# A graph attention kernel on one core: 128-partition transfers, normalisation on ScalarE, eight PSUM banks, later source gathers

### What does this kernel compute?

```python
def gat_conv(x, edge_index, edge_attr, W, a_src, a_dst, We, a_edge, b):
    src, dst = (edge_index[0], edge_index[1])
    n = x.shape[0]
    xs = x @ W
    al_s = xs @ a_src
    al_d = xs @ a_dst
    al_e = edge_attr @ We @ a_edge
    a = al_s[src] + al_d[dst] + al_e
    a = jnp.where(a > 0, a, 0.2 * a)
    m = jax.ops.segment_max(a, dst, num_segments=n)
    e = jnp.exp(a - m[dst])
    s = jax.ops.segment_sum(e, dst, num_segments=n)
    w = e / (s[dst] + 1e-16)
    out = jax.ops.segment_sum(w[:, None] * xs[src], dst, num_segments=n)
    return out + x + b
...
out = jnp.where(is_var, ov, jnp.where(is_red, orr, oi))
return jax.nn.relu(out)
...
x = _layernorm(x + _L0_gnn_ref(x, edge_index, edge_attr_16, node_type_3, ...))
```

### Which lines change?

Buffers and DRAM tensors that had 125 partitions (`xs_rows`, `y_rows`, `hot_rows`, `src_idx`, `dlocT`) get 128. The three rows of types (`first_rows`) and the three of biases become the last three rows of `hot_rows` and of `yb`. GpSimd gathers 24 groups as before, and the other 43 only once `v_red` has come to 92 of the 98 node groups. In the last stage the products use eight PSUM banks instead of four, so that ScalarE presets up to seven groups ahead instead of three; VectorE's six of 16 normalisations go to ScalarE. The load of the edge attributes moves behind the copy of the types, and the steps that use it start three node groups later. The index tables follow from the eight banks.

```diff
@@ -79,6 +79,7 @@
     CODES = 6
+    AHEAD = 24
     XZ = 6
@@ -86,11 +87,10 @@
     local_rows = nc.dram_tensor("local_rows", (PAD_STEPS, EP), bf16).ap()
-    first_rows = nc.dram_tensor("first_rows", (T, PAD_STEPS, P), f8).ap()
     code_rows = nc.dram_tensor("code_rows", (TILES, EP), bf16).ap()
-    xs_rows = nc.dram_tensor("xs_rows", (EP, TILES, C), fp32).ap()
-    y_rows = nc.dram_tensor("y_rows", (EP, TILES, C), fp32).ap()
-    hot_rows = nc.dram_tensor("hot_rows", (EP, RUN, P), f8).ap()
+    xs_rows = nc.dram_tensor("xs_rows", (P, TILES, C), fp32).ap()
+    y_rows = nc.dram_tensor("y_rows", (P, TILES, C), fp32).ap()
+    hot_rows = nc.dram_tensor("hot_rows", (P, PAD_STEPS, P), f8).ap()
     w_rows = nc.dram_tensor("w_rows", (TILES, EP), fp32).ap()
@@ -136,7 +136,7 @@
         dL = sb("dL", [LANES, LE], i32)
-        src_idx = sb("src_idx", [EP, TILES], i32)
+        src_idx = sb("src_idx", [P, TILES], i32)
         d4f = sb("d4f", [LANES, Q])
@@ -186,14 +186,14 @@
         xD = areaB[:, 0:ND * 8 * P].rearrange("p (k j c) -> p k j c", k=ND, j=8)
-        xs = areaB[0:EP, 0:XS * PAIR * C].rearrange("p (k n) -> p k n", k=XS)
+        xs = areaB[:, 0:XS * PAIR * C].rearrange("p (k n) -> p k n", k=XS)
         xm = areaB[:, 3072:3072 + 2 * T * G * EP].rearrange("p (a t n) -> p a t n", a=2, t=T)
-        yb = areaB[0:EP, 5376:5376 + YB * PAIR * C].rearrange("p (k j c) -> p k j c", k=YB, j=PAIR)
-        xg = areaB[0:EP, 8192:8192 + 4 * PAIR * C].rearrange("p (k j c) -> p k j c", k=4, j=PAIR)
+        yb = areaB[:, 5376:5376 + YB * PAIR * C].rearrange("p (k j c) -> p k j c", k=YB, j=PAIR)
+        xg = areaB[:, 8192:8192 + 4 * PAIR * C].rearrange("p (k j c) -> p k j c", k=4, j=PAIR)
         xz = areaB[:, :].rearrange("p (k j c) -> p k j c", k=XZ, j=16)
...
         areaC = sb("areaC", [P, 4 * YC * P + HB * 1024])
-        hotb = areaC[0:EP, 4 * YC * P:].bitcast(f8).rearrange("p (k n) -> p k n", k=HB)
+        hotb = areaC[:, 4 * YC * P:].bitcast(f8).rearrange("p (k n) -> p k n", k=HB)
         X_sum = areaC[0:EP, 0:TILES * 4]
@@ -404,11 +403,6 @@
                     loaded += 1
-                if g == 60:
-                    sp.wait_ge(v_first, T)
-                    for t in range(T):
-                        sp.dma_start(first_rows[t].rearrange("(i p) n -> p i n", p=P), first_s[t])\
-                            .then_inc(s_firstrows, 16)
@@ -434,6 +428,11 @@
+            for t in range(T):
+                sp.dma_start(yb[EP + t:EP + t + 1, :, :, :].rearrange("a k j c -> a (k j) c"),
+                             convs[t][5].rearrange("(a r c) -> a r c", a=1, r=1).to_broadcast([1, YB * PAIR, C]))\
+                    .then_inc(s_bias, 16)
             for c in range(XS):
@@ -442,10 +441,6 @@
                          lane_cols(7)[:, 0:LE // 2].bitcast(bf16)).then_inc(s_coderows, 16)
-            for t in range(T):
-                sp.dma_start(ysb[EP + t:EP + t + 1, :, :, :].rearrange("a k j c -> a (k j) c"),
-                             convs[t][5].rearrange("(a r c) -> a r c", a=1, r=1).to_broadcast([1, 4 * YC, C]))\
-                    .then_inc(s_bias, 16)
             for c in range(PAIRS):
@@ -454,6 +449,11 @@
+            sp.wait_ge(v_first, T)
+            for k in range(HB):
+                sp.wait_ge(s_hot[k], 16 * ((X_CHUNKS - k + HB - 1) // HB))
+            for t in range(T):
+                sp.dma_start(hot_rows[EP + t].rearrange("(i p) n -> p i n", p=P), first_s[t]).then_inc(s_firstrows, 16)
             sp.dma_start(tabN, tabs[SB:KINDS * SB, :].rearrange("(a k i) s -> a k (i s)", a=1, k=4)).then_inc(s_tabn_in, 16)
@@ -462,7 +462,7 @@
                 n = min(YC, TILES - YC * j)
-                sp.dma_start(ysb[0:EP, j % 4, 0:n, :], y_rows[:, YC * j:YC * j + n, :]).then_inc(s_yl[j % 4], 16)
+                sp.dma_start(ysb[:, j % 4, 0:n, :], y_rows[:, YC * j:YC * j + n, :]).then_inc(s_yl[j % 4], 16)
@@ -535,7 +537,11 @@
                 gather(a_idx, i, type_s[:, i, :], type_rows, s_type_g)
-            for h in range(8, PAIRS):
+            for h in range(8, AHEAD):
+                gather_group(h)
+            pool.wait_ge(v_red, NODE8 - 6)
+            for h in range(AHEAD, PAIRS):
                 gather_group(h)
@@ -543,14 +549,10 @@
                 k = c % HR
-                pool.dma_start(hotN[0:EP, k, :], hot_rows[:, c * HC:(c + 1) * HC, :].rearrange("p s n -> p (s n)"))\
+                pool.dma_start(hotN[:, k, :], hot_rows[:, c * HC:(c + 1) * HC, :].rearrange("p s n -> p (s n)"))\
                     .then_inc(s_hotn[k], 16)
-                pool.dma_start(hotN[EP:P, k, :], first_rows[:, c * HC:(c + 1) * HC, :].rearrange("t s n -> t (s n)"))\
-                    .then_inc(s_hotn[k], 16)
             pool.wait_ge(s_firstrows, 16 * T)
-            for k in range(HB):
-                pool.wait_ge(s_hot[k], 16 * ((X_CHUNKS - k + HB - 1) // HB))
             pool.wait_ge(s_wrows, 16)
@@ -562,7 +564,7 @@
                 if i % 2 == 0:
-                    pool.wait_ge(s_hotn[c % HR], 32 * (c // HR + 1))
+                    pool.wait_ge(s_hotn[c % HR], 16 * (c // HR + 1))
                 if s >= MR:
@@ -781,8 +783,12 @@
+            pe.wait_ge(a_wS, 3)
+            for k in range(4):
+                last = mm(bank(k), lhsT=zeros_b[:, 0:P], rhs=zeros_b[:, :], start=True, stop=True)
+            last.then_inc(p_bank, 1)
             pe.wait_ge(s_tabn_in, 16)
-            pe.wait_ge(s_bias, 16 * T)
             y_flat = ysb[:, :, :, :].rearrange("p k j c -> p (k j c)")
@@ -814,7 +820,6 @@
                     act.dma_start(col[:, t:t + 1], a.rearrange("(c a) -> c a", a=1)).then_inc(s_par, 16)
-            act.dma_start(attr[:, 0:LE * ED], edge_attr.rearrange("(p j) d -> p (j d)", j=LE)).then_inc(s_attr, 16)
@@ -823,28 +828,31 @@
+            act.dma_start(attr[:, 0:LE * ED], edge_attr.rearrange("(p j) d -> p (j d)", j=LE)).then_inc(s_attr, 16)
             for g in range(NODE8):
...
                 last.then_inc(a_red, 1)
-                if g < 16:
-                    j = g
+                if 3 <= g < 19:
+                    j = g - 3
                     act.wait_ge(p_attrT, j + 1)
...
                     copy(attrT[:, j % 2, :], bank(4 + j % 2)[:, 0:4 * LANES]).then_inc(a_attrT, 1)
-                if g in (5, 9, 13, 17):
-                    k = (g - 5) // 4
+                if g in (8, 12, 16, 20):
+                    k = (g - 8) // 4
                     act.wait_ge(p_attr, 4 * (k + 1))
...
                         .then_inc(a_attr, 1)
-                if g in (19, 20, 21):
-                    k = g - 19
+                if g in (22, 23, 24):
+                    k = g - 22
                     act.wait_ge(p_dl, k + 1)
+                    act.wait_ge(s_pad, 4)
                     n = 512 if k < 2 else 256
-                    copy(dlocT[:, 512 * k:512 * k + n], bank(4 + k % 2)[0:EP, 0:n]).then_inc(a_dl, 1)
+                    copy(dlocT[0:EP, 512 * k:512 * k + n], bank(4 + k % 2)[0:EP, 0:n]).then_inc(a_dl, 1)
                 if g == 50:
@@ -875,7 +884,7 @@
                 copy(als[:, h * G:h * G + n], got[:, :, C])
-                copy(yb[:, c % YB, (h % 2) * G:(h % 2) * G + n, :], got[:, :, 0:C]).then_inc(a_y, 1)
+                copy(yb[0:EP, c % YB, (h % 2) * G:(h % 2) * G + n, :], got[:, :, 0:C]).then_inc(a_y, 1)
                 if h % 2 == 1 or h == GROUPS - 1:
@@ -899,7 +908,6 @@
                 act.wait_ge(a_norm, c + 1)
-                act.wait_ge(v_norm, c + 1)
                 full = min(16, BLOCKS - 1 - 16 * c)
@@ -912,16 +920,16 @@
                     act.wait_ge(s_xl[c % XZ], 16 * (c // XZ + (2 if c == SUPER - 1 else 1)))
-                if g >= 4:
-                    act.wait_ge(v_z, g - 3)
-                copy(bank(4 + g % 4), xz[:, c % XZ, 4 * (g % 4):4 * (g % 4) + 4, :].rearrange("p j c -> p (j c)"))\
+                if g == 4:
+                    act.wait_ge(p_bank, 2)
+                if g >= 8:
+                    act.wait_ge(v_z, g - 7)
+                copy(bank((4 + g) % 8), xz[:, c % XZ, 4 * (g % 4):4 * (g % 4) + 4, :].rearrange("p j c -> p (j c)"))\
                     .then_inc(a_pre, 1)
...
                 nc.scalar.activation(std[:, c % 2, :], st[:, c % 2, :, 4], ACT.Sqrt, bias=eps[:, :]).then_inc(a_std, 1)
-            ACT_NORM = 10
@@ -929,7 +937,7 @@
                                                 bias=nbias[:, c % 2, j:j + 1], scale=rstd[:, c % 2, j:j + 1])
-                if hi == ACT_NORM:
+                if hi == 16:
                     last.then_inc(a_norm, 1)
@@ -945,17 +953,17 @@
             act.wait_ge(p_bank, 1)
-            for g in range(3):
+            for g in range(7):
                 preset(g)
...
                     g = 4 * c + u
-                    if g + 3 < NB // 4:
-                        preset(g + 3)
+                    if g + 7 < NB // 4:
+                        preset(g + 7)
                     if c and u == 0:
...
                     if c and u >= 1:
```

(51 more changed lines are left out.)

### What did one profiled run look like?

One profiled execution on the slowest core, in us unless ns is written; L12 is line 12 of the kernel. 1 busy time (PEld: TensorE's weight loads), 2 busy tenths in 40 slices (PEclk: granted clock), 3 DMA queues, 4 the chain that ended last, 5 costly groups with the idle time before them and its releaser, 6 DMA issues.

```text
span 1910.7 us, 24260 instructions
## 1 busy us (share of the span) xinstructions
PE 1090.3 (57%) x6835; PEld 969.9 (51%) x6837; DVE 1207.1 (63%) x2720; ACT 538.7 (28%) x1871; POOL 971.6 (51%) x813
## 2 busy tenths in 40 slices
PE   2567654555567555566677665264555565565654
PEld 1446432334457555566676664254544465564644
DVE  4755664666437444555666555166767777888988
ACT  1342332332001101111111111032445445555555
POOL 4388888888888888200000000665555554554552
PEclk9999999999999777777888777688888877778787
DMA  5799999997665555433333333566778777877773
GB/s 141 190 256 294 267 278 270 273 279 238 215 199 164 190 184 189 165 145 144 147 147 147 145 145 101 164 179 185 210 211 230 217 217 230 227 220 216 230 237 108
DMA packets 335799, 381.94 MB, mean 200 GB/s; under 512 B 49476, under 2 KB 262941, under 8 KB 335576
## 3 DMA queue, kind: packets, MB, share of 16 engines
q1 hardware_dynamic: 140685, 163.47, 27.5%
q10 hardware_dynamic: 148384, 144.24, 25.8%
q0 software_dynamic: 46608, 72.69, 13.8%
HBM read 257.00 MB, written 122.88 MB: 199 GB/s over the span
## 4 chain that ended last, share of the span: by engine, by line
DMA 55%; PE 15%; DVE 12%; issue 7%; ACT 5%; SPq 3%; ACTq 2%; POOL 1%; DVEq 0%; POOLq 0%
DMA areaB<-xs_rows 24%; DMA out_dram<-areaB 20%; DMA areaA<-local_rows 8%; PE ps L679 5%; PE ps L740 4%; PE ps L804 3%; ACT areaB L930 3%; DVE areaB L1190 2%; PE ps L580 2%; DVE areaA L1168 1%; DVE areaB L1378 1%; ACTq L894 1%; ACT areaB L829 1%; DVE areaB L1352 1%; DMA type_rows<-type_b 1%
## 5 line engine op out<-in xcount | busy, mean ns | idle before, releaser
L509 POOL DMA_INDIRECT areaB<-in_x_dram,src_idx x400 | 537.0, 1343 | 123.3 <-issue 121.2
L804 PE MATMUL ps<-areaC,areaA 128*128 x2368 | 381.4, 329 | 290.2 <-ACT ps L810 178.4
L804 PEld LDWEIGHTS ps<-areaC,areaA 128*128 128x128 f32 x2368 | 353.7, 237 | 317.9 <-issue 317.7
L569 POOL TENSOR_TENSOR areaA<-areaD,wS 128x1024 f32<-128x1024 fp8e4 x148 | 281.1, 1900 | 310.3 <-PE ps L804 306.2
L1269 DVE SCALAR_TENSOR_TENSOR areaB<-codeb,ps 128x375 f32<-128x375 bf16 (+1 forms) x402 | 194.1, 539 | 249.6 <-PE ps L580 247.1
L740 PE MATMUL ps<-WV,areaB 128*125 128x129 f32 x2400 | 339.8, 303 | 9.8 <-DVE areaB L1269 9.2
L740 PEld LDWEIGHTS ps<-WV,areaB 128*125 128x125 f32 x2400 | 329.5, 218 | 11.5 <-DVE areaB L1269 10.3
L679 PE MATMUL ps<-T,areaA 128*125 x1181 | 179.7, 261 | 189.0 <-DVE areaA L1168 130.5
L679 PEld LDWEIGHTS ps<-T,areaA 128*125 128x125 bf16 x1181 | 174.4, 180 | 207.4 <-issue 204.4
L509 POOL DMA_INDIRECT areaA<-w_rows,b_idx x10 | 9.5, 953 | 421.5 <-DMA w_rows<-areaD 418.8
L930 ACT ACTIVATE areaB<-areaB,nbias,rstd 128x128 f32<-128x128 f32 x490 | 202.6, 480 | 32.3 <-DVE nbias L1372 31.6
(11 more groups left out here) (209 smaller groups left out, 877.7 us busy)
## 6 DMA issues: line engine op xcount, KB each, us to landing
areaB<-in_x_dram SPq DMA_DIRECT2D x97, 512.0 KB, 6.6
out_dram<-areaB ACTq DMA_DIRECT2D x48, 1024.0 KB, 10.7
areaA<-local_rows SPq DMA_DIRECT2D x37, 1000.0 KB
areaC<-y_rows SPq DMA_DIRECT2D x50, 500.0 KB
xs_rows<-areaB POOLq DMA_DIRECT2D x66, 375.0 KB, 7.2
areaB<-xs_rows SPq DMA_DIRECT2D x66, 375.0 KB
y_rows<-areaB ACTq DMA_DIRECT2D x66, 375.0 KB
hot_rows<-areaC SPq DMA_DIRECT2D x37, 500.0 KB
```

The costliest lines, as they stand in the source:

```text
L509: pool.indirect_dma_start(out=into, out_offset=None, in_=table, in_offset=bass.IndirectOffsetOnAxis(ap=idx[:, j:j + 1], axis=0)).then_inc( ...
L569: pool.tensor_tensor(M[:, s % MR:s % MR + CHUNK, :], hotN[:, c % HR, at:at + CHUNK * P].rearrange("p (s n) -> p s n", n=P), wS[:, s:s + CH ...
L804: mm(ps[:, bass.ds(at[u], P)], lhsT=M[:, (s0 + u) % MR, :], rhs=y_flat[:, bass.ds(at[CHUNK + u], P)], start=False, stop=True, skip_group_c ...
```

### How fast was the old version?

| | us |
|---|---|
| median of 3 runs (lowest, highest) | 1918.73 (1909.25, 1928.6) |
| profiled execution, its own time | 1912.54 |
| its span | 1910.7 |
| VectorE busy | 1207.1 (63%) |
| TensorE matmul busy, weight load busy | 1090.3 (57%), 969.9 (51%) |
| GpSimd busy | 971.6 (51%) |
| ScalarE busy | 538.7 (28%) |

### What was predicted before the run?

The prediction took full DMA engines to bound the first stage, slow 125-partition reads the row stage, then TensorE, and the store-to-load cycle the last stage. -110 + 20 - 25 - 50 = -165 us gave about 1,750 us, range 1,665 to 1,850.

### Faster or slower?

The kernel now needs 19.6% less time.

The changed kernel takes 1540.74 us (median of 4 runs, 1534.96 to 1544.93), beside 1913.99 us for the kernel before (4 runs, 1908.83 to 1928.6): a ratio of 0.8038, with a 95% interval of 0.7981 to 0.8095. The profiled execution took 1537.67 us, with a span of 1535.6 us.

The account below looks back on a forecast made before the run.

Parts of the forecast that it names:

- Why the reads were slow: Row stage: 28 us reads of xs_rows are slow because 125 partitions use few of 16 DMA engines; 128 would mend it.
- The floor of the row stage: Row stage: TensorE's 5.97 us a group becomes the floor, about 6.8 us expected instead of 8.46; -110 us over 67 groups.
- handovers: Row stage: TensorE's handovers lift its 5.97 us a group to about 6.8 us.
- The later gathers: First stage: some 16 groups of gathers leave the full DMA engines, -25 us; beside the row stage they cost +20 us.
- the +20: Row stage: later gathers running beside it take back 20 us of its gain.
- The last stage: Last stage: more banks, ScalarE's share and evenly spread reads save about 1 us a cycle, -50 us for 49 cycles.
- the predicted -165 us: Whole kernel: sum of -110 and +20 (row stage), -25 (first stage) and -50 (last stage).
- -90 with the gathers beside it: Row stage: the -110 us of faster groups taken together with the +20 us of gathers running beside them.

### Why the time fell by 373 us, more than twice what was predicted

The main cause is the number of partitions of the transfers. 125 rows can be divided evenly over no more than 5 of the 16 DMA engines, 128 over all 16; that the division is what counts is inferred from four cuts. With the transfers of the changed kernel cut in 125 and 3 partitions, and all else kept, the kernel took 1920.02 us, the time of before; cut in 112 and 16 it took 1539.57 us, the time of the changed one; with 124 and 4 it took 2113.36 us, with 126 and 2 1548.85 us. In the row stage after the gathers, the DMA engines moved 118 GB/s with 124 and 144 GB/s with 125. The page "DMA: Bandwidth & Descriptors" of the Trainium skill, section "Why a DMA increments its semaphore by 16 and not by 1", states that a transfer goes to the largest number of engines, up to 16, that divides the slowest dimension of both sides, some direct copies from GpSimd apart. By that rule 124, 125, 126 and 112 give 4, 5, 14 and 16 engines, and the order of the four times and the ratio of 118 to 144 GB/s between 124 and 125 agree with it.

Two thirds of the gain lie in the row stage, from the first to the last of its products: 579.1 us before and 336.3 us after, for 67 groups of six tiles. TensorE and VectorE take a group in two halves of three tiles.

The prediction was 1750 us, with a range of 1665 to 1850 us, from four steps.

**Why the reads were slow.** It took the 28 us reads of `xs_rows` as spread over few DMA engines, and the runs with the cut transfers agree. The trace of before bore it out in one more place: SyncE itself was held while it issued them. From the timeline of SyncE before (start, length, what):

```profile
907.88 9.42 SPq L434 DMA_DIRECT2D areaB<-xs_rows  x2
917.36 7.10 SPq L415 DMA_DIRECT2D hot_rows<-areaC  x1
924.88 9.58 SPq L434 DMA_DIRECT2D areaB<-xs_rows  x2
```

Issues of 5 to 7 us, back to back, at a DMA share of 0.38 fit a path that was full while the mean over 16 engines looked idle. In the changed kernel an issue of such a read has a median of 0.32 us. The stores of the one-hots (`hot_rows`, 125 partitions too) stood in the same queue, so a read's 28 us also hold its wait behind others; how much each kind of transfer added was not taken apart.

**The floor of the row stage: the step that failed.** The prediction took TensorE's busy time in the old row stage, 5.97 us a group, as the floor, and expected 6.8 us with handovers, so -110 us. Measured were 336.3 / 67 = 5.02 us a group, and -242.8 us. TensorE's busy time in the starved stage is no floor, because it was taken at a clock of 0.81: part of the work ran at the lower level, 1.2 GHz, after TensorE had stood still. The timeline of TensorE before shows both, behind a wait for the read (in brackets) and in the groups that had landed by then:

```profile
919.60 0.89 PE L580 MATMUL ps<-ident,areaB 125*128 125x125 f32 x3 [5.12 <-DMA areaB<-xs_rows]
...
920.28 4.08 PE L740 MATMUL ps<-WV,areaB 128*125 128x129 f32 x18
...
924.69 2.15 PE L740 MATMUL ps<-WV,areaB 128*125 128x129 f32 x18
...
927.00 2.16 PE L740 MATMUL ps<-WV,areaB 128*125 128x129 f32 x18
...
936.45 0.89 PE L580 MATMUL ps<-ident,areaB 125*128 125x125 f32 x3 [4.97 <-DMA areaB<-xs_rows]
```

18 matmuls take 4.08 us after 5.12 us of standing still, and 2.15 us when fed, with the next 18 beginning 2.31 us later. Two such halves are 4.6 us a group, TensorE's need when it is fed. It stood still like this every 16.85 us, for every second group. What set the pace of the changed kernel was then VectorE: one piece of the one-hots and three masks take it 2.50 us a half, 5.00 us a group, without a pause, and a half took 2.31 us once the one-hots were done, at 849 us. So the handovers, priced at 0.83 us a group, cost 0.4 us at most, and the 5.97 us held about 1.3 us of clock loss. With the reads out of the way the granted clock was 1.00 (600 to 820 us), so the waiting and the clock loss behind it went together. The page "TensorE: Matmul & The Clock Gate" of the Trainium skill, section "Part 1: The HAM clock gate", says that "the default state is throttled, and activity releases the throttle"; the 0.81 of the starved and the 1.00 of the fed row stage agree with it.

**The later gathers.** The prediction allowed +20 us in the row stage for gathers beside it, and -25 us in the first stage. With all gathers from the start, and the last of them done some 120 us into the row stage, this stage was no shorter (336.1 against 336.3 us), so the +20 were not there: GpSimd's gathers and the row stage both fit in 338 GB/s, and a half took 2.50 us beside the gathers and after them. The first stage gained 47.9 us. 11.2 us of these are the later gathers (products at 556.9 us without them, at 545.7 us with them), and 17.1 us the even transfers (562.8 us with the cut in 125 and 3). The other 20 us were not taken apart; candidates are the moved load of the edge attributes and the gathers themselves, which take GpSimd less time with 128 rows than with 125. The first stage was not as bound by its bytes as the prediction took it to be: with all gathers from the start and 128 partitions, 304 GB/s were moved between 250 and 400 us, against 274 GB/s before.

**The last stage.** The prediction counted -50 us, and -82.4 us were measured. It had the mechanism of the old cycle, a store and some 3 us of work until the next: with the cut in 125 and 3 one such cycle had a store of 11.14 us and 3.4 us behind it, and the banks and ScalarE's share brought 0.8 us. It undersized what even transfers give, since it read the DMA share of 0.78 as little room. The last stage before moved 222 GB/s at that share, and the one after 254 GB/s at 0.83. The even transfers with the old last stage brought 58.9 us. The banks with ScalarE's share, which trade VectorE's 405 busy us of 450 for 345, brought another 23.5 us in the profiled executions and 17 us in the medians.

Of the 210 us between the predicted -165 us and the profile's -375 us, 153 are the row stage's (-90 with the gathers beside it against -242.8), 32 the last stage's, 23 the first stage's and 2 the softmax part's.

### What carries over to other kernels?

Give a DMA transfer a partition count that many engines divide: a tile of 125 rows, natural for 50,000 edges, cost this kernel a fifth of its time, and padding it to 128 adds 2.4% to the bytes (384 KB instead of 375 KB a group). A low mean DMA share with long reads, and an issuing queue held for microseconds at each issue, point to a few full engines and not to idle ones. Take TensorE's floor in a starved stage from a stretch in which it was fed, not from its busy share, since its clock suffers with it, and then ask which other engine will set the pace: here it was VectorE, 0.4 us a group above TensorE. And parts of a change that are worth nothing alone, as the banks and ScalarE's share here, can be worth something once the limit above them is gone.

### What did the runs show of the hardware?

An indirect gather of 128 rows costs GpSimd less time than one of 125. The same line, before and then after (min/median/max ns):

```profile
L509 POOL DMA_INDIRECT areaB<-in_x_dram,src_idx x400: 1192/1205/4165, 7.3 to 777.2; - x134
...
L509 POOL DMA_INDIRECT areaD<-dst_rows,b_idx x10: 941/946/982, 73.6 to 84.9; - x10
```

```profile
L511 POOL DMA_INDIRECT areaB<-in_x_dram,src_idx x400: 940/945/4912, 7.1 to 803.1; - x134
```

The small gathers of before, with 128 indices each, already took 946 ns.

GpSimd's own puts to `xs_rows` did not suffer as SyncE's reads did: those of 125 partitions landed in 7.2 us in the kernel before, and those of 128 in 6.4 us after.

The granted clock in the records was 0.55 from 100 to 450 us in the kernel cut in 126 and 2, and 1.00 in the changed kernel, with the same busy time of TensorE (225 and 227 us) and the same 261 ns median of its 1,181 small matmuls there; the products began at 547.5 and 545.7 us. Ten executions of the kernel cut in 125 and 3 show the same: four were recorded with a mean clock of 0.742 to 0.748 and took 1916 to 1927 us, six with 0.858 to 0.862 and took 1910 to 1923 us. Here the record of the clock and the times don't go together, and no run tells why; the lower clock of the starved row stage is seen in the durations too (4.08 against 2.15 us for the same 18 matmuls).
